# A layer of convolution, attention and experts on eight cores: biases of q, k and v folded into centred weights, epsilon as a bias of the squares, two matmuls for the cumulative sums

### Which function is being tuned?

```python
# token block: two layer norms with gains g and biases b, EPS = 1e-5
y = layer_norm(expand(silu(conv(silu(compress(x))))) + x, g_conv_norm, b_conv_norm)
y = layer_norm(ff2(gelu(ff1(y))) + y, g_ff_norm, b_ff_norm)
h = max over 3 neighbouring tokens of y                    # 748 tokens left
# attention block on n3 = (h - mean(h)) * rsqrt(var(h) + EPS)
qkv = n3 @ qkv_w.T + qkv_b
q = (elu(q) + 1.0) / sqrt(16);  k = elu(k) + 1.0
lambdas = 0.9 + 0.1 * sigmoid(n3 @ decay_w.T + decay_b)
log_lambda_cum = clip(cumsum(log(lambdas), axis=1), -50.0, 50.0)
# decayed linear attention, output projection, RMS norm, residual
# then layer norm, shared experts and 8 routed experts (top 2 of 4 in one of 2 groups), residual
```

### Which lines change?

The weights of q, k and v are replaced once, while chunk 0 is at its `z` step, by centred weights plus a share of the bias in every row; the input `n3` then gets 1 added as it is copied. The bias matmuls of v, q and k go. Epsilon goes into the square as a bias, so the centred matmuls have 128 instead of 130 columns. The cumulative sum takes two matmuls per chunk, on sums that GpSimd makes. The preparation of bias rows on VectorE shrinks and moves to the middle of its work on weights; the orders of all engines and the counts of constant matmuls change.

```diff
@@ -84,27 +84,27 @@
 BROW = {"v": (0, TILES * VD), "out": (TILES * VD, TILES * (VD + NC1)),
-        "gate": (TILES * (VD + NC1), TILES * (VD + NC1 + NG)),
-        "eps": (TILES * (VD + NC1 + NG), TILES * (VD + 2 * NC1 + NG))}
-NBROW = TILES * (VD + 2 * NC1 + NG)
+        "gate": (TILES * (VD + NC1), TILES * (VD + NC1 + NG))}
+NBROW = TILES * (VD + NC1 + NG)
+TILED = BROW["out"][0]
...
 ORDERS = dict(
-    PE="00w101010011001010110010100101010010000100111010010011001100000111111101111001111",
-    ACT="00011101001010100110010100101001000100001101100101001010110010101111111100110111",
-    DVE="w0w000w1111000011w1001www01101w000110ww01000100001w0010111010011100110001110111110110001111",
-    POOL="00011010011010001w101000w0w0w111111w10010000010110ww0w1110000101011100011111001011001111",
+    PE="0w0101010010010100010010101001010001011000111010100111001100000111111101110011111",
+    ACT="00101011000010010010101100010001000101100111010010100111100011101111110010011111",
+    DVE="00w0w01ww1011000ww0w10010110001001w0100ww10001w01100101101011110100010100111111110001011111",
+    POOL="1000110000011w0w110ww10000010010w0001001w11w111111100101w0011000010101011111000010111111",
 )
...
 FILLS = [
-    dict(compress=14, conv=2, y=1, ff1=6, pool=27, ln3=6, hn=9, ktm=7, out=1, f=3, gate=3),
-    dict(conv=4, ff1=5, z=1, pool=16, v=2, ktm=2, at=1, out=3, gate=5, h1=1, e5=4),
+    dict(compress=24, y=8, ff1=4, pool=20, ln3=1, hn=3, v=8, qk=1, ktm=5, cum=5, out=4),
+    dict(compress=1, ff1=6, z=2, pool=29, ln3=1, out=1, gate=4, h1=2, e5=6),
 ]
@@ -146,13 +146,12 @@
         w_hi, w_lo = sb("w_hi", [D, NSPLIT], F32R), sb("w_lo", [D, NSPLIT], F32R)
-        brow_s, brow_h, brow_r = sb("brow_s", [D, NBROW]), sb("brow_h", [D, NBROW], F32R), sb("brow_r", [D, NBROW], F32R)
+        brow_s, brow_h, brow_r = sb("brow_s", [D, NBROW]), sb("brow_h", [D, NBROW - TILED], F32R), sb("brow_r", [D, NBROW - TILED], F32R)
         bexp_s, bexp_h, bexp_r = sb("bexp_s", [D, D]), sb("bexp_h", [D, D], F32R), sb("bexp_r", [D, D], F32R)
...
-        brow_qk, elu_s = sb("elu_rows", [D, D], F32R), sb("elu_rows_s", [D, D])
-        elu_h, pick, picked, minus1 = sb("elu_rows_h", [D, D], F32R), sb("pick", [D, 4]), sb("picked", [D, 2, TILE], F32R), sb("minus1", [D, 1])
-        twice = sb("twice", [D, 4])
+        minus1, plus1, root_eps, share, qk_share = (sb(n, [D, 2 if n == "qk_share" else 1]) for n in (
+            "minus1", "plus1", "root_eps", "share", "qk_share"))
         xs = both("x", [D, WIDE + 1])
@@ -169,9 +168,10 @@
         q_own = both("q_own", [D, GH, WIDE])
-        lam, lam_den, logl = (both(n, [D, TILES, HEADS]) for n in ("lam", "lam_den", "logl"))
+        lam, lam_den = (both(n, [D, TILES, HEADS]) for n in ("lam", "lam_den"))
+        logl = both("logl", [D, TILES + 1, HEADS])
         cum = both("cum", [D, TILES, HEADS])
-        logl_sum = sb("logl_sum", [D, HEADS])
+        logl_sum = sb("logl_sum", [D, TILES, HEADS])
         ktm = both("k_tm", [D, TILES, D])
@@ -311,7 +311,7 @@
                 MS(vd[c][:, :, :, HE:HP], 0.0).then_inc(pads, 1)
-            MS(elu_s[:, :], 0.0).then_inc(padded, 1)
+            MS(plus1[:, :], 1.0)
             MS(minus1[:, :], -1.0).then_inc(padded, 1)
@@ -337,10 +337,17 @@
                         last_rows = rows_of(0, TILES - 1)
-                        TT(logl_sum[:, :], logl[0][:, 0, :], logl[0][:, 1, :], ALU.add).then_inc(logl_summed, 1)
-                        pool.wait_ge(logl_summed, 1)
-                        TT(logl_sum[0:last_rows, :], logl_sum[0:last_rows, :], logl[0][0:last_rows, TILES - 1, :],
+                        TT(logl[0][:, TILES, :], logl[0][:, 0, :], logl[0][:, 1, :], ALU.add).then_inc(logl_summed, 1)
+                        TT(logl_sum[:, 0, :], logl[0][:, 0, :], logl[0][:, 1, :], ALU.add).then_inc(logl_summed, 1)
+                        pool.wait_ge(logl_summed, 2)
+                        TT(logl_sum[0:last_rows, 0, :], logl_sum[0:last_rows, 0, :], logl[0][0:last_rows, TILES - 1, :],
                            ALU.add).then_inc(logl_summed, 1)
+                    if name == "ktm" and c:
+
+                        pool.wait_ge(s["log_ready"], 1)
+                        for j in range(TILES - 1):
+                            pool.wait_ge(logl_summed, 3 + j)
+                            TT(logl_sum[:, j + 1, :], logl_sum[:, j, :], logl[1][:, j, :], ALU.add).then_inc(logl_summed, 1)
                     if name == "res" and c:
@@ -389,7 +396,6 @@
                               stop=True)
-                last = nc.tensor.transpose(PS[0:4, BANKS - 1, 2 * D:3 * D], twice[:, :], w("ident"))
                 last.then_inc(folded_pe, 1)
@@ -418,18 +424,18 @@
                     for j in range(TILES):
-                        mm(PS[:, B + 1 + j, 0:NC1], src[:, at + j * TILE:at + (j + 1) * TILE], w("center"), start=True,
-                           stop=False)
+                        mm(PS[:, B + 1 + j, 0:D], src[:, at + j * TILE:at + (j + 1) * TILE], w("center", 0, D),
+                           start=True, stop=False)
                 def projected(src, name):
-                    lo, hi = WCOLS[name]
+                    lo = WCOLS[name][0]
                     for j in range(TILES):
-                        mm(PS[:, B + 1 + j, 0:NC1], src[:, tile(j)], W[0:HALF + 1, lo:hi], start=False,
+                        mm(PS[:, B + 1 + j, 0:D], src[:, tile(j)], W[0:HALF + 1, lo:lo + D], start=False,
                            stop=True).then_inc(s["pe_ln"], 1)
...
                     lo, hi = BROW[name]
-                    mm(PS[:, B + b, 0:hi - lo], ones2[:, :], brow_r[:, lo:hi], start=True, stop=False,
+                    mm(PS[:, B + b, 0:hi - lo], ones2[:, :], brow_r[:, lo - TILED:hi - TILED], start=True, stop=False,
                        skip_group_check=True)
@@ -450,7 +456,6 @@
                     pe.wait_ge(folded, 1)
-                    pe.wait_ge(padded, 7)
                 residual(xs[c], c)
@@ -489,19 +494,28 @@
+                if c == 0:
+
+                    pe.wait_ge(w_rest, 16)
+                    pe.wait_ge(b_in, 64)
+                    q_at, v_at = WCOLS["q"][0], WCOLS["v"][0] - WCOLS["q"][0]
+                    mm(PS[:, B, 0:v_at + VD], w("center", 0, D), W[:, q_at:q_at + v_at + VD], start=True, stop=False,
+                       skip_group_check=True)
+                    for n in range(2):
+                        mm(PS[:, B, n * D:(n + 1) * D], qk_share[:, n:n + 1].broadcast_to([D, D]), w("ident"),
+                           start=False, stop=False, skip_group_check=True)
+                    mm(PS[:, B, v_at:v_at + VD], share[0:1, :].broadcast_to([1, D]), brow_s[0:1, 0:VD], start=False,
+                       stop=True, skip_group_check=True).then_inc(folded_pe, 1)
                 pe.wait_ge(s["norm_ready"], 2)
+                pe.wait_ge(folded, 2)
                 to_cm(ntm[c], 0, "pe_y")
...
-                pe.wait_ge(b_split, 8)
-                for j in range(TILES):
-                    mm(PS[:, B + 1 + j, 0:NC1], ones2[:, :], brow_r[:, BROW["eps"][0]:BROW["eps"][0] + NC1], start=True,
-                       stop=False)
                 pe.wait_ge(s["pooled"], 2)
                 for j in range(TILES):
-                    mm(PS[:, B + 1 + j, 0:NC1], h[c][:, tile(j)], w("center"), start=False,
+                    mm(PS[:, B + 1 + j, 0:D], h[c][:, tile(j)], w("center", 0, D), start=True,
                        stop=True).then_inc(s["pe_ln"], 1)
@@ -512,21 +526,18 @@
-                pe.wait_ge(w_rest, 16)
+                pe.wait_ge(folded, 2)
                 pe.wait_ge(s["held_ready"], 1)
-                bias("v", 0)
                 pe.wait_ge(s["n3_ready"], 1)
                 for j in range(TILES):
-                    last = mm(PS[:, B, j * VD:(j + 1) * VD], n3[c][:, tile(j)], w("v"), start=False,
+                    last = mm(PS[:, B, j * VD:(j + 1) * VD], n3[c][:, tile(j)], w("v"), start=j == 0,
                               stop=j == TILES - 1, skip_group_check=True)
...
                 for n, name in enumerate("qk"):
-                    mm(tiled(PS[:, B + 2 + n, 0:WIDE]), brow_qk[:, :], picked[:, n, :].unsqueeze(1).broadcast_to([D, TILES, TILE]),
-                       start=True, stop=False)
-                    mm(PS[:, B + 2 + n, 0:WIDE], w(name), n3[c][:, :], start=False, stop=True).then_inc(s["pe_qk"], 1)
+                    mm(PS[:, B + 2 + n, 0:WIDE], w(name), n3[c][:, :], start=True, stop=True).then_inc(s["pe_qk"], 1)
                 yield "qk"
@@ -538,16 +549,14 @@
                 pe.wait_ge(s["ktm_ready"], 1)
+                pe.wait_ge(s["log_ready"], 1)
+                mm(place, w("tri"), logl[c][:, 0:TILES, :], start=True, stop=False, skip_group_check=True)
+                pe.wait_ge(logl_summed, 5 if c else 1)
                 if c:
-                    pe.wait_ge(logl_summed, 2)
-                    mm(place, w("ones"), logl_sum[:, :].unsqueeze(1).broadcast_to([D, TILES, HEADS]), start=True,
```

(81 more changed lines are left out.)

### What does the profiler show before the change?

How to read it: one execution, slowest core, us unless ns; L and a number is a source line. 1 busy time by engine, 2 the same in 40 slices (tenths; PEclk the granted TensorE clock), 3 DMA queues, 4 the chain that set the end, 5 groups by cost and what they waited for, 6 DMA issues and landing times.

```text
span 97.9 us, 1773 instructions; the slowest of 8 cores (96.9 to 97.9 us)
## 1 busy us (share of the span) xinstructions
PE 89.4 (91%) x619; PEld 69.3 (71%) x619; DVE 61.3 (63%) x201; ACT 48.2 (49%) x152; POOL 35.8 (37%) x60
## 2 busy tenths in 40 slices
PE   6999989797899999999984989999999999999960
PEld 4465777596888854738561879989788889787750
DVE  4804377745947688897839673983834867643281
ACT  5033587375748619411056449356561695444400
POOL 4800305306634940340040040443204294586650
PEclk9999999999999999999999999999999999999999
DMA  2979940000000000000000000000000000000111
GB/s 43 223 201 240 326 181 7 0 0 0 3 0 3 0 0 7 0 0 0 0 0 0 7 0 0 0 0 7 0 3 0 0 3 27 7 27 0 27 33 43
DMA packets 1750, 3.47 MB, mean 35 GB/s; under 512 B 333, under 2 KB 1483, under 8 KB 1613
## 3 DMA queue, kind: packets, MB, share of 16 engines
q1 hardware_dynamic: 1597, 3.31, 12.8%
q10 hardware_dynamic: 144, 0.04, 0.2%
HBM read 2.97 MB, written 0.38 MB: 34 GB/s over the span
## 4 chain that ended last, share of the span: by engine, by line
PE 75%; DVE 10%; ACT 7%; POOL 3%; issue 2%; DVEq 0%
PE PS L704 6%; PE PS L706 5%; PE PS L705 5%; PE PS L561 4%; PE PS L383 4%; PE PS L655 4%; PE PS L398 3%; PE PS L660 3%; PE PS L582 3%; PE PS L656 3%; PE PS L674 3%; POOL rstd L335 3%; PE PS L601 3%; PE PS L529 3%; PE PS L410 3%; PE PS L421 2%
## 5 line engine op out<-in xcount | busy, mean ns | idle before, releaser
L326 POOL TENSOR_TENSOR w_lo<-split_staged,w_hi 128x384 fp32r<-128x384 f32 x8 | 8.2, 1037 | 12.5 <-DVE w_hi L956 12.5
L383 PE MATMUL PS<-busy 128*128 128x256 f32 x66 | 12.6, 308 | 0.0
L335 POOL TENSOR_TENSOR rstd<-var,weights 128x3 f32<-128x3 f32 x6 | 6.1, 1014 | 17.8 <-ACT squares L727 17.8
L383 PEld LDWEIGHTS PS<-busy 128*128 128x128 f32 x66 | 9.4, 193 | 2.3 <-issue 2.2
L704 PE MATMUL PS<-w_hi,h_hi 128*128 128x512 f32 (+1 forms) x26 | 10.1, 389 | 0.0
L705 PE MATMUL PS<-w_lo,h_hi 128*128 128x512 f32 (+1 forms) x26 | 9.8, 378 | 0.0
L706 PE MATMUL PS<-w_hi,h_lo 128*128 128x512 f32 (+1 forms) x26 | 9.8, 378 | 0.0
L868 ACT ACTIVATE scores<-PS,comb 128x128 f32<-128x128 f32 x20 | 5.7, 369 | 5.4 <-PE PS L706 5.4
L1177 DVE SCALAR_TENSOR_TENSOR held<-PS,comb,held 128x128 f32<-128x128 f32 x12 | 4.2, 347 | 5.9 <-PE PS L706 5.9
L1035 DVE TENSOR_TENSOR scores<-PS,weights 128x512 f32<-128x512 f32 x12 | 7.7, 682 | 0.0
L727 ACT ACTIVATE squares<-PS 128x130 f32<-128x130 f32 x18 | 4.8, 272 | 4.1 <-PE PS L427 2.2
(11 more groups left out here) (217 smaller groups left out, 226.8 us busy)
## 6 DMA issues: line engine op xcount, KB each, us to landing
split_staged<-wsplit SPq DMA_DIRECT2D x1, 1536.0 KB, 10.6
weights<-wpack SPq DMA_DIRECT2D x1, 705.0 KB, 8.6
out<-held SPq DMA_DIRECT2D x4, 64.0 KB
weights<-wpack SPq DMA_DIRECT2D x1, 225.0 KB, 3.1
x<-x_cm SPq DMA_DIRECT2D x1, 192.5 KB, 2.8
x<-x_cm SPq DMA_DIRECT2D x1, 183.5 KB, 6.6
out<-held SPq DMA_DIRECT2D x1, 63.0 KB
out<-held SPq DMA_DIRECT2D x1, 55.0 KB
```

What stands on the lines that cost most here:

```text
L326: TT(w_lo[:, cols], staged[:, cols], w_hi[:, cols].bitcast(F32), ALU.subtract).then_inc(w_low, 1)
L335: TT(rstd[c][:, :], var[c][:, :], w("halfneg"), ALU.pow).then_inc(s["rstd_ready"], 1)
L383: mm(PS[:, CB * c + FREE_BANK[name], 0:BUSY], busy[:, 0:D], busy[:, :], start=True, stop=True)
```

### What were the times without the change?

| | before |
|---|---|
| median of 3 runs | 100.93 us (99.78 to 104.73) |
| the profiled execution's own time | 99.76 us |
| its span, first to last instruction of the slowest core | 97.9 us (cores 96.9 to 97.9) |
| mean granted TensorE clock, die 0 / die 1 | 0.998 / 1.000 |
| busy: TensorE | 89.4 us (91%), 619 matmuls |
| busy: VectorE / ScalarE / GpSimd | 61.3 / 48.2 / 35.8 us |
| busy: matmuls on the constant tile (L383, 66 of them) | 12.6 us |
| chain that ended last | PE 75%, DVE 10%, ACT 7%, POOL 3%, issue 2% |

### Faster or slower?

About level: a run takes 0.4% less time than it did.

| | before | after |
|---|---|---|
| median of 20 runs | 100.11 us (99.67 to 104.76) | 99.59 us (99.08 to 99.78) |
| ratio to before | | 0.996, 95% interval 0.9941 to 0.9978 |
| span of the slowest core | 97.9 us | 97.9 us (cores 96.9 to 97.9) |
| busy: TensorE / VectorE | 89.4 / 61.3 us | 89.9 / 58.6 us |
| busy: ScalarE / GpSimd | 48.2 / 35.8 us | 50.1 / 35.2 us |

The kernel is 0.4% faster: a real difference, well within 2%. The ratio compares the 20 executions after with the 12 of 20 before that were not in a slower state, with a core at a lower granted clock (the other eight took 101.6 to 104.76 us), so it shows a little less than the medians do, which differ by 0.5 us. TensorE has fewer matmuls but more busy time, since the opening loop grew.

What follows compares the result with a forecast made beforehand. The prediction took TensorE to bound the kernel: 2.0 us for removed matmuls, less 0.2 for the fold and 0.8 for the opening loop, plus 0.4 for orders, gives 1.4 us less, 99.5 us from 100.93, range 97.3 to 101.4.

Steps and rivals of the forecast that it cites:

- within 2%: Outcome case for the whole kernel: time within 2% of before, chance 0.56, against 0.36 faster and 0.08 slower.
- matmuls removed there shorten the chain by their own time: TensorE, chunk 0's v to the end of attention: bias matmuls and part of the cumulative sums removed save 2.0 us.
- the cumulative sums: TensorE, both chunks: chunk 1 loses L543 and half of L548, chunk 0 another such half, about 0.7 us together.
- The opening loop of 24 instead of 14 constant matmuls: Start of TensorE: ten more constant matmuls, 2.25 us at the slow rate, counted as 0.8 us lost.
- The fold of the biases into the weights: TensorE and ScalarE: 0.65 us plus 0.9 us of added work, mostly inside a wait, counted as 0.2 us lost.
- GpSimd's reciprocal root: The 0.85 us GpSimd step, with TensorE running five constant matmuls meanwhile, into which the fold was said to fall.
- The new orders and counts: Chunk 0 runs ahead and chunk 1's first SiLU precedes chunk 0's squares: 0.4 us gained.

### Why was the prediction right about the side and wrong about the size?

The forecast was a gain of 1.4 us with "within 2%" likeliest; the kernel gained 0.4% (0.9941 to 0.9978 as a ratio), about 0.4 us. The main cause of the small gain: the removed matmuls were worth a third of their own time (0.65 us of 2.0), and the longer opening loop took back at least as much (0.7 to 0.9 us).

- **The failed step: "matmuls removed there shorten the chain by their own time", 2.0 us.** The kernel before with these matmuls taken out, its orders kept and no fold, took 99.2 us against 100.0, ratio 0.9935 (0.9915 to 0.9955), so 0.65 us. That holds the epsilon matmuls too, which the 2.0 us left out, and the cumulative sums were put at 0.7 us where the chain of the kernel before gives 0.76 (0.33 and twice half of 0.43). A queue without idle time had been read as the limit. In fact TensorE, ScalarE and VectorE were nearly level from 27 to 34 us: with the matmuls gone TensorE waits 0.6 us for ScalarE's copy of the normalised tile and 0.4 us more than before for VectorE's maximum, and chunk 1's v starts at 33.12 us instead of 33.00. The piece that did shorten the path by its own time is the cumulative sum of chunk 1, 0.99 us down to 0.55.
- **The opening loop of 24 instead of 14 constant matmuls, predicted at 0.8 us: right.** With 14 the changed kernel took 98.66 us, ratio 0.9888 (0.9861 to 0.9914), against 99.59 and 0.996 with 24: 0.9 us by the medians, 0.7 by the ratios. The delay runs unchanged to the end. It alone turns a change of 1.1% into one of 0.4%. How much of the loop comes back differs by core: chunk 1's convolution starts 0.18 us earlier with 14 on core 2, which then waits 1.36 us for the weights that VectorE prepares, and 1.86 us earlier on core 7.
- **The fold of the biases into the weights, predicted at 0.2 us beyond its wait: right for the delay, but not for what it does to the clock.** Its pieces were put at 1.55 us and took 2.06, all on the chain, but the tile they delay was ready only 0.35 us before; on a core at full clock the step was 0.28 us shorter without the fold. That it falls into GpSimd's reciprocal root, the reason given, holds only by the new orders: with the orders of before the same fold cost 2.4 us and the kernel was slower than before, ratio 1.0178 (1.0138 to 1.0218). And without the fold the changed kernel was slower, 101.12 us, ratio 1.0138 (1.0102 to 1.0175), with TensorE idle for 1.9 us in one piece and a lower mean clock, 0.966 to 0.981, on two to four cores of each execution. No step of the prediction had this.
- **The new orders and counts, given 0.4 us: too low, about 0.8 us.** The profiled executions show it core by core. From the start of chunk 1's convolution to the end the kernel before takes 86.58 us (mean of eight cores, all within 0.1), without the removed matmuls 85.82, with the new orders and counts as well 85.68 (changed kernel without the fold, six cores at full clock), and with the fold 85.98. So behind this point the removed matmuls are worth 0.76 us, the new orders 0.14, and the fold costs 0.30. Ahead of it the mean start is 10.94 us in the kernel before, 10.31 with the new orders and a loop of 14, and 11.50 with 24: there the new orders bring 0.6 us. Between the opening loop and this point the kernel before has six constant matmuls and the changed one has one: on core 0 they take 0.34 and 0.55 us against 0.31, about the size of the gain, but no run shows it alone. With 0.7 to 0.9 us for the loop all this adds up to 0.3 to 0.5 us faster, as measured. The old arithmetic with the new orders could not show it, as it waited 2.6 us for VectorE's preparation and took 109.16 us.
- **The squares' bias was not foreseen.** A square took 365 ns with the bias read from a tile and 273 ns without, which the prediction passed over. Without it the kernel was at ratio 0.998 (0.9964 to 0.9997), no faster than with it, so it did not matter. The Trainium skill, "ScalarE: Activation LUTs", section "What ACT_TABLE_LOAD costs", gives about 93 ns for each such operand; the trace agrees, with 92 ns.

Errors of opposite sign (1.35 us too much for the matmuls, about 0.4 too little for the orders) left the total within the range. That 99.5 us was forecast and 99.59 measured is luck: the sum started from 100.93 us, the median of three executions, and that of 20 was 100.11.

### What carries over to other kernels?

An engine without idle time is not yet the limit: look at how late its inputs were ready. Where the next engine's chain ends only tenths later, removing work from the first is worth those tenths and no more. Filler work at the start that goes on after the inputs have landed delays everything behind it, here by 0.7 to 0.9 us for ten more matmuls. And work that is moved into a wait keeps its price only as long as the order of the queues puts it there: the fold cost 0.3 us in one order and 2.4 us in the other.

### What did the runs show of the hardware?

The first matmuls ran at about half the later rate for a time that differs by core: the 24 of the opening loop took 4.61 us on core 4, 4.75 on core 2, 4.98 on core 0 and 5.28 on core 7 of one execution (0.22 us each while slow, 0.12 us for the same number of columns later), although the granted clock is recorded as 1.00 there. It differs from one execution to another too: the same loop took 5.28 us on core 5 of the changed kernel, 5.15 without the bias of the squares and 4.20 without the fold. The Trainium skill, "TensorE: Matmul & The Clock Gate", section "Part 1: The HAM clock gate (the "warmup" mystery)", says that the number of slow matmuls at the start is not fixed but varies from run to run; the traces agree, with 5.28, 5.15 and 4.20 us on the same core.

In the kernel without the fold all eight cores had one wait of TensorE of 1.8 to 1.9 us at chunk 0's second norm. On two of them the granted clock fell to 0.50, the 1.2 GHz level, behind it, and they took 98.4 and 98.5 us against 96.2 to 96.9 for the six others, which kept the full clock. In the other four executions it was two to four cores, and not always the same ones.
